# FFN depthwise taps as 32x32 diagonal blocks on TensorE's tiles, in a decoder block of one launch

## The chip, the cores and the metric

One Trainium2 chip runs the program on 8 cores. Each core takes one sequence of the batch (8 x 256 x 256) with all weights, and the cores exchange nothing. The metric is the device time of the slowest core in microseconds. The engines of a core are named as in the profile: PE (TensorE, PEld its weight loads), DVE (VectorE), ACT (ScalarE), POOL (GpSimd) and SP (SyncE, which issues most DMAs).

## The reference

Three sublayers follow each other: two Mamba layers, a cross attention, and an FFN with quantised products and a depthwise convolution over the sequence. Only the last is touched.

```python
def act_quant(x):
    scale = 127.0 / jnp.clip(jnp.max(jnp.abs(x), axis=-1, keepdims=True), 1e-05)
    return jnp.clip(jnp.round(x * scale), -128, 127) / scale

h = bit_linear(x, w1)                          # 256 -> 1024, x by act_quant, w to -1/0/1
h = depthwise_conv1d(h.transpose(0, 2, 1), conv_w, conv_b)   # 3 taps, padding 1, one filter a channel
h = h.transpose(0, 2, 1)
h = jax.nn.silu(h)
return bit_linear(h, w2)                       # 1024 -> 256, h by act_quant: maximum over 1024 channels

x = _layernorm(x + mamba(x)); x = _layernorm(x + xattn(x, ctx)); x = _layernorm(x + ffn(x))
```

## The kernel before

Tokens are worked on in two tiles of 128 (t = 0, 1). The Mamba part visits two layers of two tiles each (four visits), and its last visits overlap with the attention of tile 0. The attention of tile 1 overlaps with the FFN of tile 0, and the FFN of tile 1 comes last. One table, `ORDER`, lists steps by name, for instance `("tap_first", 0)`. Each engine walks the table and issues its own part of every step, so the table is the order of each engine's queue. Semaphores tie the engines together, and an engine works strictly in the order of its queue.

In the FFN the hidden layer lies channel by partition: 1024 channels are KH = 8 chunks of 128 partitions, and `hidden[:, e, :]` holds chunk e over 256 tokens and a zero column at either end. `settled(t)` are the outputs of the convolution that are complete with tile t: 127 tokens for t = 0, 129 for t = 1. The steps for a tile are:

- `linear_1(t, half)` on PE (L1082), `unscale(t, half)` on DVE (L1666): four chunks each, `hidden_ready` counts them.
- Chunks 0 to 3 have their taps on PE: `tap_first(c)` (L1097) for t = 0 and `tap(c)` (L1110) for t = 1 multiply two chunks by 128 x 128 diagonal matrices, three taps that add up in PSUM. ACT takes silu with the bias from PSUM (`silu_first`, L1380; `silu_tapped`, L1397).
- Chunks 4 to 7 have them on ACT and DVE: `middle_tap(t, c)` (L1370) on ACT writes the middle tap and bias, `outer_taps(t, c)` (L1678, L1682) on DVE adds the outer two, and `silu_hidden(t)` (L1389) on ACT takes silu of four chunks.
- `turn_hidden(t, half)` (L1128) turns four chunks on PE, `largest(t, half)` (L1691) on DVE takes the maximum of each token, `scale_first` or `scale_hidden` make the scales, `scale_rows(t)` (L1148, L1152) spreads them over partitions on PE, and `quantise_hidden(t, c)` (L1736, L1739) on DVE rounds. Token 127 belongs to tile 1 and has its own `largest_edge` and `turn_edge`.
- `linear_2(c)` (L1164) is the last product, over both tiles for half of the chunks. `add_ffn(t)` (L1744) and `last_norm(t)` end the kernel.

Between them stand steps of tile 1's attention: `turn_recip`, `spread_recip`, `weigh_values` (L1022, four column strips of PE side by side, one head pair in each), `normalise_o`, `project_o` (L1053), `add_o` (L1622), `root_2` on POOL (L1909), `norm_2`, `quantise`, `turn_tokens` (L1064). `keep_clock(bank, n)` (L731) issues n matmuls with zeros into a bank that nobody reads, where PE would pause.

The 128 x 128 diagonals of chunks 0 to 3 (768 KB) are loaded in the last visit into the tile `conv_diag`, once the Mamba convolution no longer needs it.

Of the kernel before, what the change touches and what calls it, by code (L numbers as in the profile page):

```python
# [76 lines left out]

W_X_IN = 0
# [17 lines left out]
    ("copy_x", 0, 0), ("statistics", 1), ("sort_heads",), ("tap_diagonals", 0, 2), ("convolve", 0, 0), ("copy_x", 0, 1),  # L96
    ("table", 0), ("tap_diagonals", 0, 3), ("convolve", 0, 1), ("root", 1), ("clear_values",), ("sum_weights", 0),
    ("silus", 0), ("project_rows", 0), ("table", 1), ("copy_rows", 0), ("project_dt", 0), ("turn_rows", 0),
    ("spread_rows", 0), ("softplus", 0), ("table", 2), ("scale_x", 0), ("b_diagonals", 0), ("turn_dtx", 0),
    ("copy_spread", 0), ("copy_dtxT", 0), ("mask_off",), ("normalise", 1), ("unit_input", 0, 0),  # L100
    ("unit_decay", 0, 0), ("project_keys",), ("unit_input", 0, 1), ("unit_decay", 0, 1),
    ("unit_input", 0, 2), ("turn_x", 1), ("unit_decay", 0, 2), ("project_values",),
    ("scan", 0, 0), ("copy_keys",), ("scan", 0, 1), ("project_z", 0), ("copy_values",), ("scan", 0, 2),
    ("unit_decay", 0, 3), ("unit_input", 0, 4), ("unit_input", 0, 3), ("unit_decay", 0, 4), ("copy_z", 0),
    ("unit_input", 0, 5), ("skip", 0), ("scan", 0, 3), ("copy_hT", 1), ("mean_weights", 0), ("weigh", 0, 1),
    ("unit_decay", 0, 5), ("scan", 0, 4), ("project_x", 1, 0), ("project_x", 1, 1), ("weigh", 0, 2),
    ("unit_decay", 0, 6), ("invert_mean", 0), ("weigh", 0, 0), ("quantise_weights", 0, 0), ("unit_decay", 0, 7),
    ("unit_input", 0, 6), ("unit_input", 0, 7), ("add_unit", 0, 0), ("copy_x", 1, 0), ("scan", 0, 5),
    ("add_unit", 0, 1), ("copy_x", 1, 1), ("unit_decay", 0, 8), ("convolve", 1, 0), ("quantise_weights", 0, 1),
    ("unit_input", 0, 9), ("unit_decay", 0, 9), ("convolve", 1, 1), ("scan", 0, 6), ("table", 3),  # L110
    ("quantise_weights", 0, 2), ("weigh", 0, 4), ("add_unit", 0, 2), ("silus", 1), ("project_rows", 1),
# [97 lines left out]
    ("invert_sums", 1), ("dve_copy_probs", 1, 5), ("tap_first", 0), ("unscale", 0, 1), ("quantise_weights", 1, 1),  # L209
    ("turn_recip", 1), ("turn_probs", 1, 7), ("copy_recip", 1), ("copy_probs", 1, 6), ("spread_recip", 1),  # L210
    ("copy_probs", 1, 7), ("quantise_weights", 1, 2), ("middle_tap", 0, 2), ("weigh_values", 1, 1),
    ("copy_recip_rows", 1), ("table", 12), ("normalise_o", 1), ("silu_first", 0), ("outer_taps", 0, 2),
    ("project_o", 1), ("middle_tap", 0, 3), ("outer_taps", 0, 3), ("tap_first", 1), ("add_o", 1), ("silu_first", 1),
    ("root_2", 1), ("silu_hidden", 0), ("turn_hidden", 0, 0), ("largest", 0, 0), ("turn_hidden", 0, 1), ("norm_2", 1),
    ("largest", 0, 1), ("quantise", 1), ("turn_tokens", 1), ("scale_first",), ("copy_tokens", 1), ("linear_1", 1, 0),
    ("linear_1", 1, 1), ("unscale", 1, 0), ("scale_rows", 0), ("unscale", 1, 1), ("tap", 0), ("quantise_hidden", 0, 0),
    ("middle_tap", 1, 2), ("middle_tap", 1, 3), ("outer_taps", 1, 2), ("tap", 1), ("silu_tapped", 0),
    ("outer_taps", 1, 3), ("silu_tapped", 1), ("quantise_hidden", 0, 1), ("silu_hidden", 1), ("turn_hidden", 1, 0),
    ("turn_hidden", 1, 1), ("largest_edge",), ("largest", 1, 0), ("turn_edge",), ("largest", 1, 1), ("scale_hidden",),
# [14 lines left out]
def decoder_block(nc, ctx, d):  # L234
# [66 lines left out]
    rows = sb("rows", [P, 3, D])  # L301
    taps = sb("taps", [P, KH, TAPS + 1])
# [46 lines left out]
    ffn_diag = conv_diag[:, 0:KH // 2 * TAPS, :]  # L349
# [142 lines left out]
    tap_mid = sem("tap_mid")  # L492
    tap_low = sem("tap_low")
    hidden_conv_ready = sem("hidden_conv_ready")
# [128 lines left out]
    first_bank = (bank[1], d_bank[0])  # L623
# [26 lines left out]
    with nc.Block() as block:  # L650

        @block.sync
        def _(sp):
# [24 lines left out]
            for v in range(VISITS):  # L678
# [16 lines left out]
                if v == 0:  # L695
# [7 lines left out]
                    sp.dma_start(taps[:, :, :], d["taps"]).then_inc(late_loaded, 16)  # L703
                    sp.dma_start(spread[:, :], d["spread"]).then_inc(late_loaded, 16)
# [19 lines left out]
        def _(pe):  # L724
# [244 lines left out]
            def project_q(t):  # L969

                pe.wait_ge(late_loaded, 80)
# [1024 lines left out]
```

## Time and profile before

| | |
|---|---|
| Time of 3 runs, us | 229.43 median (228.81 to 230.07) |
| The profiled execution: time, us | 229.04 |
| Its span on the slowest core (core 5), us | 227.3 |
| Spans of the cores, us | 211.2 (core 3), 212.5 (core 2), 225.5 to 227.3 (the other six) |
| Granted clock, mean of a core | 0.997 and 0.985 on cores 3 and 2, 0.850 to 0.862 on the others |
| Busy on core 5 | PE 90%, DVE 73%, ACT 67%, POOL 56% |
| Chain that ended last | PE 75%, DVE 11%, ACT 6% |
| Taps on core 5, us | PE 1.56, 1.50 and 2.84 (L1097 twice, L1110) |

The profile is one execution on the slowest core. The span runs from its first to its last instruction, and the time as measured is a little longer. A granted clock of 1.00 is 2.4 GHz. A PE row of 32-bit operands counts each matmul twice, and PE's matmuls are pipelined, so that the next one starts before the row's busy time is over. Weight loads stand under PEld. `<-` in brackets names who ended an engine's idle time.

### The profile page before, as it was taken

What the parts mean: (1) busy time and instruction counts of PE and PEld (TensorE: products, weight loads), DVE (VectorE), ACT (ScalarE), POOL (GpSimd) and SP (SyncE); (2) the same over time, 40 slices, a digit from 0 to 9 for tenths busy, and PEclk for the clock granted to TensorE, in tenths of its full rate; (3) what the DMA queues carried; (4) which work ended last, traced back from release to release, by engine and by line L of the source; (5) the groups of instructions that cost most, each with busy time, mean ns of one, the idle gap of its engine ahead of it and who ended that gap; (6) DMA issues with size and microseconds to landing.
All of it is one profiled execution on the core that took longest, in us unless ns stands there. A gap on an engine that the chain in (4) does not pass through costs nothing.

```text
span 227.3 us, 3854 instructions; the slowest of 8 cores (211.2 to 227.3 us)
## 1 busy us (share of the span) xinstructions
PE 204.8 (90%) x1265; PEld 158.4 (70%) x1265; DVE 166.2 (73%) x282; ACT 152.0 (67%) x446; POOL 127.0 (56%) x164
## 2 busy tenths in 40 slices
PE   4899999998999999899999797899999999987780
PEld 1686779875978987796988586568766646764640
DVE  1144769789979278889944988599757688877955
ACT  2374999799867898688869872699544167641500
POOL 3820575889898858998976787789501200000002
PEclk9999988888888888888888887788888888999998
DMA  6980899479700029000005910000000000000001
GB/s 144 282 255 11 155 270 312 140 205 229 236 5 0 0 54 226 27 0 0 3 3 80 253 66 0 0 0 3 0 0 0 3 0 3 3 0 0 3 0 46
DMA packets 8151, 17.14 MB, mean 75 GB/s; under 512 B 914, under 2 KB 5666, under 8 KB 7492
## 3 DMA queue, kind: packets, MB, share of 16 engines
q1 hardware_dynamic: 7716, 16.60, 27.6%
q10 hardware_dynamic: 416, 0.31, 0.5%
q8 instruction: 10, 0.16, 0.3%
q14 instruction: 9, 0.07, 0.1%
HBM read 16.58 MB, written 0.33 MB: 74 GB/s over the span
## 4 chain that ended last, share of the span: by engine, by line
PE 75%; DVE 11%; ACT 6%; issue 4%; DMA 1%; POOL 1%; POOLq 0%; DVEq 0%; ACTq 0%
PE y_ps L898 13%; PE u_ps L877 9%; PE bank L772 7%; PE bank L756 4%; PE bank L924 3%; PE y_ps L1022 3%; PE y_ps L792 3%; PE y_ps L731 3%; PE bank L996 2%; PE bank L829 2%; PE bank L801 2%; PE u_ps L731 2%; PE bank L1008 2%; ACT c_rows L1333 2%; PE y_ps L857 2%
## 5 line engine op out<-in xcount | busy, mean ns | idle before, releaser
L1871 POOL TENSOR_TENSOR u_sb<-dtx,b_rows 128x512 f32<-128x512 f32 x40 | 52.0, 1305 | 18.7 <-DVE state L1463 9.4
L1895 POOL TENSOR_TENSOR weighted<-state,c_rows 128x512 f32<-128x512 f32 x40 | 51.6, 1297 | 13.0 <-PE y_ps L898 10.2
L1463 DVE TENSOR_TENSOR_SCAN state<-d_ps,u_sb 128x512 f32<-128x512 f32 x40 | 47.9, 1208 | 6.1 <-POOL u_sb L1883 4.3
L1286 ACT ACTIVATE d_ps<-dt,negA 128x127 f32<-128x127 f32 x160 | 48.6, 357 | 2.0 <-DVE state L1463 2.0
L898 PE MATMUL y_ps<-ident,weighted 128*128 128x128 f32 x256 | 41.2, 311 | 0.0
L898 PEld LDWEIGHTS y_ps<-ident,weighted 128*128 128x128 f32 x256 | 34.5, 159 | 4.1 <-issue 1.4
L1909 POOL TENSOR_TENSOR ln_rstd<-ln_var,minus_half 128x1 f32<-128x1 f32 x8 | 4.9, 616 | 56.2 <-DVE ln_var L1548 56.2
L1463 DVE TENSOR_TENSOR_SCAN u_ps<-decay,u_ps 128x512 f32<-128x512 f32 x24 | 29.2, 1219 | 5.4 <-PE u_ps L877 2.3
L877 PE MATMUL u_ps<-b_diag,dtxT 128*128 128x256 f32 x96 | 30.0, 443 | 2.4 <-DVE weighted L1477 1.7
L1286 ACT ACTIVATE decay<-dt,negA 128x127 f32<-128x127 f32 x96 | 30.4, 392 | 0.0
L877 PEld LDWEIGHTS u_ps<-b_diag,dtxT 128*128 128x128 f32 x96 | 19.3, 220 | 8.0 <-DVE weighted L1477 2.4
L1477 DVE TENSOR_TENSOR weighted<-u_ps,c_rows 128x512 f32<-128x512 f32 x24 | 16.2, 677 | 3.8 <-PE y_ps L898 3.8
L772 PE MATMUL bank<-conv_in,conv_diag 128*128 128x128 f32 x128 | 17.4, 299 | 0.0
L772 PEld LDWEIGHTS bank<-conv_in,conv_diag 128*128 128x128 f32 x128 | 17.0, 215 | 0.1
L1190 ACT ACT_TABLE_LOAD x13 | 16.7, 1283 | 0.2
L731 PE MATMUL y_ps<-zero_b 128*128 128x512 bf16 x26 | 9.7, 494 | 1.8 <-POOLq L1784 1.8
L1333 ACT ACTIVATE c_rows<-bank,negmax 128x256 f32<-128x256 f32 x20 | 9.2, 474 | 3.0 <-DVE negmax L1594 3.0
L731 PE MATMUL u_ps<-zero_b 128*128 128x512 bf16 x34 | 9.7, 381 | 0.7 <-DVE amax L1643 0.7
L756 PEld LDWEIGHTS bank<-hT,w_in 128*128 128x128 f32 x64 | 9.8, 237 | 0.7 <-ACT hT L1208 0.3
L756 PE MATMUL bank<-hT,w_in 128*128 128x128 f32 x64 | 10.0, 323 | 0.0
L1594 DVE TENSOR_REDUCE negmax<-bank 128x2 f32<-128x512 f32 x10 | 6.6, 681 | 3.8 <-PE bank L999 3.8
L792 PE MATMUL y_ps<-w_mix,hT 128*128 128x512 f32 x16 | 8.9, 684 | 0.5 <-issue 0.5
(252 smaller groups left out, 348.7 us busy)
## 6 DMA issues: line engine op xcount, KB each, us to landing
c_rows<-bc_rows_dram SPq DMA_DIRECT2D x4, 1024.0 KB, 10.1
state<-in_ffn_w SPq DMA_DIRECT2D x2, 1024.0 KB, 13.4
b_rows<-bc_rows_dram SPq DMA_DIRECT2D x2, 640.0 KB, 6.0
w_mix<-in_w_mix SPq DMA_DIRECT2D x2, 512.0 KB, 10.3
w_out<-in_w_out SPq DMA_DIRECT2D x2, 512.0 KB, 14.8
conv_diag<-in_tap_diag SPq DMA_DIRECT2D x1, 1024.0 KB, 13.1
b_rows<-bc_rows_dram SPq DMA_DIRECT2D x2, 384.0 KB, 7.1
conv_diag<-in_ffn_diag SPq DMA_DIRECT2D x1, 768.0 KB, 12.5
```

The lines of the kernel that those rows point to most:

```text
L731: pe.matmul(free[:, :], zero_b[:, :], four, start=True, stop=True)
L756: mm = pe.matmul(half_bank(half)[:, e % 2 * W:(e % 2 + 1) * W], w_in[layer(v)][:, k * E + e * P:k * E + (e + 1) * P], hT[:, k, :], start=( ...
L772: mm = pe.matmul(half_bank(half)[:, e % 2 * W:(e % 2 + 1) * W], conv_diag[:, e * CONV + c, :], conv_in[layer(v)][:, e, tile(v) * W + c:til ...
L792: mm = pe.matmul(y_ps[v % 2][:, :], hT[:, k, :], w_mix[layer(v)][:, W_Z + k * E:W_Z + (k + 1) * E], start=(k == 0), stop=(k == KD - 1))
L877: mm = pe.matmul(u_ps[g % 2][:, e * 2 * W:(e + 1) * 2 * W], dtxT[v % 2][:, (chunk(s) + e) * P:(chunk(s) + e + 1) * P], b_diag[v % 2][:, 2 ...
L898: mm = pe.matmul(y_ps[v % 2][:, (chunk(s) + e) * P:(chunk(s) + e + 1) * P], weighted[g % RING][:, e, n, :], ident[:, :], start=False, stop ...
L1190: act.preload_act_table_set(TABLES[k])
L1286: a = nc.scalar.activation(hold(g)[0][:, e, n, 1:], dt[v % 2][:, chunk(s) + e, 1:], ACT.Exp, scale=negA[layer(v)][:, chunk(s) + e, k:k + 1])
L1463: nc.vector.tensor_tensor_scan(into, decays, u, 0.0, ALU.mult, ALU.add).then_inc(scanned, 1)
L1477: nc.vector.tensor_tensor(weighted[g % RING][:, :, :, :], scans(g), c_rows[v % 2][:, 2 * pair(s):2 * pair(s) + 2, :].unsqueeze(1).to_broad ...
L1871: nc.gpsimd.tensor_tensor(u_sb[g % INPUTS][:, :, :, :], dtx[v % 2][:, chunk(s):chunk(s) + 2, :].unsqueeze(2).to_broadcast([P, 2, 2, W]), b ...
L1895: nc.gpsimd.tensor_tensor(weighted[g % RING][:, :, :, :], state[:, slot(s), :, :].rearrange("p (e n) l -> p e n l", e=2), c_rows[v % 2][:, ...
```

## The change

All eight chunks get their taps on PE, on tiles of 32 rows by 32 columns. A diagonal 128 x 128 matrix has only four 32 x 32 blocks that aren't zero, so a chunk and tap is four small matmuls. `taps_of(t, c)` issues 48 of them for four chunks: chunks e and e + 2 alternate, and the second of each pair (`turn` = 1) puts row strip i on column strip i + 1, so that eight tiles are in use and each PSUM bank gets, from each row strip, another 32 partitions. Its channels come out moved by 32 partitions, which the order of `ffn_w2`'s rows and of the bias makes good. The steps `middle_tap`, `outer_taps` and `silu_hidden` are gone. ACT takes silu with bias from PSUM for all chunks (`silus_of`), four instructions a step. The diagonals are 384 KB, in a tile of their own, and are loaded in the first visit among `late_loaded`.

In the table, `tap_first(0)` moves behind `spread_recip(1)`, the first tile's `largest` behind the second tile's `quantise`, both `quantise_hidden(0, .)` ahead of `tap(0)`, and `largest_edge` behind `largest(1, 0)`. Two pairs of keep-clock matmuls go with the old branch of `turn_hidden`. `linear_2` now signals after each token tile of its second half, and `add_ffn(t)` waits for t + 1.

```diff
@@ ORDER
-    ("invert_sums", 1), ("dve_copy_probs", 1, 5), ("tap_first", 0), ("unscale", 0, 1), ("quantise_weights", 1, 1),
+    ("invert_sums", 1), ("dve_copy_probs", 1, 5), ("unscale", 0, 1), ("quantise_weights", 1, 1), ("turn_recip", 1),
...
+    ffn_diag = sb("ffn_diag", [P, KH * TAPS, TILE])
...
-    ffn_diag = conv_diag[:, 0:KH // 2 * TAPS, :]
...
-    first_bank = (bank[1], d_bank[0])
+    def tap_bank(t, e):
+
+        return ([bank[1], y_ps[0]] + d_bank + [bank[1], u_ps[1]])[2 * t + e // 2]
...
                     sp.dma_start(taps[:, :, :], d["taps"]).then_inc(late_loaded, 16)
+                    sp.dma_start(ffn_diag[:, :, :], d["ffn_diag"]).then_inc(late_loaded, 16)
...
-                if v == VISITS - 1:
-
-                    sp.wait_ge(conv_ready, 2 * VISITS)
-                    sp.dma_start(ffn_diag, d["ffn_diag"]).then_inc(tap_diag_loaded, 16)
...
+            def taps_of(t, c):
+
+                at = settled(t)
+                for odd in range(2):
+                    for k in range(TAPS):
+                        for i in range(GRID):
+                            for turn in range(2):
+                                e, j = c * KH // 2 + 2 * turn + odd, (i + turn) % GRID
+                                rows_of = slice(i * TILE, (i + 1) * TILE)
+                                mm = pe.matmul(tap_bank(t, e)[j * TILE:(j + 1) * TILE, tap_at(t, e)],
+                                               ffn_diag[rows_of, e * TAPS + k, :], hidden[rows_of, e, at.start + k:at.stop + k],
+                                               start=(k == 0), stop=(k == TAPS - 1))
+                return mm
...
             def tap(c):
 
-                pe.wait_ge(tap_diag_loaded, 32)
                 wait_copied(PAIRS * TILES)
-                pe.wait_ge(hidden_ready, 2 * TILES - 1)
...
+                pe.wait_ge(hidden_ready, 2 * TILES - 1 + c)
+                pe.wait_ge(silu_ready, 2)
+                if c:
+                    pe.wait_ge(peak_step, 1)
+                taps_of(TILES - 1, c).then_inc(tapped, 1)
...
-                elif half:
-                    pe.wait_ge(hidden_conv_ready, KH)
-                    keep_clock(u_ps[0], 2)
...
-                mm.then_inc(y_ready, 1)
+                    if c:
+                        mm.then_inc(y_ready, 1)
...
+            def silus_of(t, c):
+
+                for e in range(c * KH // 2, (c + 1) * KH // 2):
+                    a = nc.scalar.activation(y[:, e, settled(t)], tap_bank(t, e)[:, tap_at(t, e)], ACT.Silu,
+                                             bias=taps[:, e, TAPS:TAPS + 1])
+                a.then_inc(silu_ready, 1)
...
-                ve.wait_ge(y_ready, 2)
+                ve.wait_ge(y_ready, t + 1)
```

On PE, around the weighing of tile 1's values, the queue before reads as follows (line, instruction, out and in, size, count; `recip` belongs to `turn_recip`, `pT,vx` to `weigh_values`, `zero_b` to keep-clock):

```order
L1097 MATMUL bank<-state,conv_diag 128x127 x6
L1035 MATMUL bank<-ident,recip 16x128
L1008 MATMUL d_ps<-ident,c_rows 128x128 x4
L1044 MATMUL bank<-recipT,spread 128x128 x2
L731 MATMUL u_ps<-zero_b 128x512 x2
L1022 MATMUL y_ps<-pT,vx 32x128 x16
```

And the same place now, with the first two rows of the 48 small matmuls, which alternate to the block's end:

```order
L1035 MATMUL bank<-ident,recip 16x128
L1008 MATMUL d_ps<-ident,c_rows 128x128 x4
L1044 MATMUL bank<-recipT,spread 128x128 x2
L731 MATMUL u_ps<-zero_b 128x512 x2
L1097 MATMUL bank<-state,ffn_diag 32x127
L1097 MATMUL y_ps<-state,ffn_diag 32x127
```

The block moved from ahead of the recip chain to behind it, directly ahead of `weigh_values`.

On DVE, from the weights' last quantising to the second tile's quantising, the queue before reads (`xc` is `normalise_o`, `b_rows<-y_ps` is `add_o`, `first_peak` is `largest(0, .)`):

```order
L1615 TENSOR_TENSOR xc<-y_ps,xc 128x256
L1678 SCALAR_TENSOR_TENSOR state<-state,taps 128x127 x2
L1682 SCALAR_TENSOR_TENSOR state<-state,taps 128x127 x2
...
L1622 TENSOR_TENSOR b_rows<-y_ps,b_rows 128x256
...
L1548 TENSOR_SCALAR ln_var<-ln_mean 128x1
L1691 TENSOR_REDUCE first_peak<-u_ps 127x1
L1552 TENSOR_SCALAR b_rows<-b_rows,ln_mean,ln_rstd 128x256
L1691 TENSOR_REDUCE first_peak<-y_ps 127x1
L1643 TENSOR_REDUCE amax<-b_rows 128x1
```

And now (the file's lines have shifted: `add_o` is L1606, `norm_2` L1536, `quantise` L1627 to L1637, `largest` L1660):

```order
L1599 TENSOR_TENSOR xc<-y_ps,xc 128x256
L1606 TENSOR_TENSOR b_rows<-y_ps,b_rows 128x256
...
L1532 TENSOR_SCALAR ln_var<-ln_mean 128x1
L1536 TENSOR_SCALAR b_rows<-b_rows,ln_mean,ln_rstd 128x256
L1627 TENSOR_REDUCE amax<-b_rows 128x1
...
L1637 TENSOR_SCALAR zs<-dt 128x256
L1660 TENSOR_REDUCE first_peak<-u_ps 127x1
L1660 TENSOR_REDUCE first_peak<-y_ps 127x1
```

The eight outer taps are gone from ahead of `add_o`, and both maxima of tile 0 stand behind the quantising of tile 1's tokens.

On ACT, from the end of tile 0's silus to the queue's end, before (`hidden` and `y` are parts of `state`, `sp_ln` and `sp_exp` belong to `copy_tokens`):

```order
L1389 ACTIVATE state<-state 128x4x127
L1360 ACTIVATE sp_ln<-y_ps 128x256
L1362 ACTIVATE sp_exp<-y_ps 128x128
L1370 ACTIVATE state<-state,taps 128x129 x4
L1397 ACTIVATE state<-d_ps,taps 128x129 x4
L1389 ACTIVATE state<-state 128x4x129
```

And now:

```order
L1370 ACTIVATE state<-d_ps,taps 128x127 x4
L1363 ACTIVATE sp_ln<-y_ps 128x256
L1365 ACTIVATE sp_exp<-y_ps 128x128
L1370 ACTIVATE state<-d_ps,taps 128x129 x4
L1370 ACTIVATE state<-bank,taps 128x129 x2
L1370 ACTIVATE state<-u_ps,taps 128x129 x2
```

Eight silus from PSUM, two steps of four, stand where four middle taps, four silus and one wide silu stood.

## Rows read from the trace of the kernel before

**Rows 1.** Head of the page.
```profile
span 227.3 us, 3854 instructions; the slowest of 8 cores (211.2 to 227.3 us)
```

**Rows 2.** Busy us of each engine, PE clock, DMA share and GB/s, 200 to 215 us.
```profile
200.00:215.00 15.00, 11.74 (x93) 9.10 (x90) 12.31 (x39) 5.48 (x16) 0.55 (x1) 1.00 0.00 1
```

**Rows 3.** Timeline of PE: start, us busy, instruction, count, idle before and releaser.
```profile
193.79 1.56 PE L1097 MATMUL bank<-state,conv_diag 128*128 128x127 f32 x12
195.18 0.27 PE L1035 MATMUL bank<-ident,recip 128*16 128x128 f32 x1
...
196.51 0.60 PE L731 MATMUL u_ps<-zero_b 128*128 128x512 bf16 x2
197.05 1.08 PE L1022 MATMUL y_ps<-pT,vx 128*32 128x128 f32 x32
198.06 0.82 PE L731 MATMUL u_ps<-zero_b 128*128 128x512 bf16 x3
198.72 1.09 PE L1053 MATMUL y_ps<-wq_wo,xc 128*128 128x256 f32 x4
...
200.29 1.50 PE L1097 MATMUL d_ps<-state,conv_diag 128*128 128x127 f32 x12
202.71 0.68 PE L1128 MATMUL u_ps<-ident,state 128*127 128x128 f32 x4 [0.92 <-ACT state L1380]
203.22 0.59 PE L731 MATMUL u_ps<-zero_b 128*128 128x512 bf16 x2
...
206.50 0.49 PE L1064 MATMUL y_ps<-sp_exp,ones 128*128 128x128 f32 x2 [0.48 <-DVE sp_exp L1650]
...
209.71 2.84 PE L1110 MATMUL d_ps<-state,conv_diag 128*128 128x129 f32 x24
213.27 0.66 PE L1128 MATMUL bank<-ident,state 128*128 128x128 f32 x4 [0.72 <-ACT state L1397]
...
220.27 1.04 PE L1164 MATMUL u_ps<-ffn_wq,state 128*128 128x256 bf16 x8
```

**Rows 4.** Windows of line L1022, then of L996: busy us and counts in flight, PE, PEld.
```profile
197.06:197.09 0.03, 0.03 (x4) 0.03 (x7) 1.00 0.00 0
...
181.00:181.10 0.10, 0.10 (x4) 0.10 (x4) 0.81 0.00 0
```

**Rows 5.** Timeline of DVE, same columns as PE's.
```profile
193.73 0.25 DVE L1608 RECIPROCAL recip<-sums 128x16 f32<-128x16 f32 x1 [0.30 <-ACT c_rows L1333]
...
201.26 0.42 DVE L1622 TENSOR_TENSOR b_rows<-y_ps,b_rows 128x256 f32<-128x256 f32 x1
...
204.03 0.40 DVE L1552 TENSOR_SCALAR b_rows<-b_rows,ln_mean,ln_rstd 128x256 f32<-128x256 f32 x1
...
204.95 0.41 DVE L1643 TENSOR_REDUCE amax<-b_rows 128x1 f32<-128x256 f32 x1
...
214.83 0.69 DVE L1691 TENSOR_REDUCE peak<-y_ps 128x1 f32<-128x512 f32 x1
...
221.34 0.48 DVE L1744 SCALAR_TENSOR_TENSOR dt<-u_ps,factor,b_rows 128x256 f32<-128x256 f32 x1 [1.43 <-PE u_ps L1164]
```

**Rows 6.** Timeline of ACT, same columns.
```profile
195.49 0.27 ACT L1348 ACTIVATE recipT<-bank 16x128 f32<-16x128 f32 x1 [1.80 <-PE bank L1035]
...
201.83 0.62 ACT L1380 ACTIVATE state<-d_ps,taps 128x127 f32<-128x127 f32 x2 [1.39 <-PE d_ps L1097]
...
212.59 0.63 ACT L1397 ACTIVATE state<-d_ps,taps 128x129 f32<-128x129 f32 x2 [0.38 <-PE d_ps L1110]
```

**Rows 7.** Timeline of POOL, same columns, 200 to 204 us.
```profile
202.62 0.55 POOL L1909 TENSOR_TENSOR ln_rstd<-ln_var,minus_half 128x1 f32<-128x1 f32 x1 [19.53 <-DVE ln_var L1548]
```

**Rows 8.** SP's queue and POOL at the second visit; DMA size and us to landing.
```profile
45.40 0.34 SPq L684 DMA_DIRECT2D b_rows<-bc_rows_dram  x1
...
56.18 2.71 POOL L1871 TENSOR_TENSOR u_sb<-dtx,b_rows 128x512 f32<-128x512 f32 x2
...
b_rows<-bc_rows_dram SPq DMA_DIRECT2D x2, 640.0 KB, 6.0
```

More of the change, by code:

```diff
@@ L75 @@
 TABLES = (SILU, SOFTPLUS, EXP) * VISITS + (SILU,)
+TILE = 32
+GRID = P // TILE
 W_X_IN = 0
@@ L95 @@
     ("tap_diagonals", 0, 0), ("negative_A", 0), ("project_x", 0, 0), ("tap_diagonals", 0, 1), ("project_x", 0, 1),
[L96 to L99, printed above, removed]
@@ L106 @@
[L106 to L110, printed above, removed]
@@ L112 @@
+    ("table", 3), ("quantise_weights", 0, 2), ("weigh", 0, 4), ("add_unit", 0, 2), ("silus", 1), ("project_rows", 1),
     ("weigh", 0, 3), ("silu_z", 0), ("scan", 0, 7), ("unit_input", 0, 8), ("copy_rows", 1), ("weigh", 0, 5),
@@ L213 @@
[L213 to L217, printed above, removed]
@@ L1088, in tap_first @@
             def tap_first(c):
-                pe.wait_ge(tap_diag_loaded, 32)
-                wait_copied(PAIRS + (4, 7)[c])
+                pe.wait_ge(late_loaded, 96)
+                wait_copied(PAIRS + (4, 8)[c])
                 pe.wait_ge(edges_ready, 1)
-                pe.wait_ge(hidden_ready, 1)
-                n = P - 1
-                for e in (2 * c, 2 * c + 1):
-                    for k in range(TAPS):
-                        mm = pe.matmul(first_bank[c][:, e % 2 * n:(e % 2 + 1) * n], ffn_diag[:, e * TAPS + k, :],
-                                       hidden[:, e, k:k + n], start=(k == 0), stop=(k == TAPS - 1))
@@ L1099, in tap_first @@
-                mm.then_inc(first_tapped, 1)
+                pe.wait_ge(hidden_ready, 2)
+                taps_of(0, c).then_inc(first_tapped, 1)
             def tap(c):
-                pe.wait_ge(tap_diag_loaded, 32)
                 wait_copied(PAIRS * TILES)
-                pe.wait_ge(hidden_ready, 2 * TILES - 1)
-                at = settled(TILES - 1)
-                n = at.stop - at.start
-                for e in (2 * c, 2 * c + 1):
-                    for k in range(TAPS):
-                        mm = pe.matmul(d_bank[c][:, e % 2 * n:(e % 2 + 1) * n], ffn_diag[:, e * TAPS + k, :],
-                                       hidden[:, e, at.start + k:at.stop + k], start=(k == 0), stop=(k == TAPS - 1))
@@ L1362, in copy_tokens @@
                 nc.scalar.activation(factor_row[:, t, :], y_ps[t][:, P:2 * P], ACT.Copy).then_inc(factor_row_ready, 1)
-            def middle_tap(t, c):
-                act.wait_ge(late_loaded, 80)
-                act.wait_ge(hidden_ready, 2 * t + c // 2 + 1)
-                at = settled(t)
-                for e in (2 * c, 2 * c + 1):
-                    nc.scalar.activation(y[:, e, at], hidden[:, e, at.start + 1:at.stop + 1], ACT.Identity,
-                                         bias=taps[:, e, TAPS:TAPS + 1], scale=taps[:, e, 1:2]).then_inc(tap_mid, 1)
+            def silus_of(t, c):
[3 more added lines that the diff above has]
+                a.then_inc(silu_ready, 1)
             def silu_first(c):
@@ L1950, in lay_out @@
     each = np.arange(P)
+    hidden_order = np.concatenate([e * P + (each - e // 2 % 2 * TILE) % P for e in range(KH)])
     def on_diagonal(a):
```

95 lines of the change are left out of this document (40 added, 55 removed).

## The prediction

> **What bounds the kernel now.** First the page's head: the profiled execution spans 227.3 us on its slowest core; it was timed at 229.04 us, so 1.7 us lie around the span [rows 1]. Then one window over the stretch where most of the change sits: from 200 to 215 us PE is busy for 11.7 us and DVE for 12.3, the clock stands at 1.00, the 2.4 GHz level [rows 2]. No engine alone is the bound there, they take turns; so I laid the timelines of PE, DVE and ACT side by side from 193 us on. Ahead of that no compute engine's order changes.
>
> What to see: PE runs without a break from its taps at 193.79 through the recip turn (195.18), the weighing of values (197.05) and the output projection (198.72) [rows 3]. Then come the turns: PE's taps from 200.29, ACT's silu at 201.83, PE's turn at 202.71, DVE's work until PE's L1064 at 206.50; again taps at 209.71, silus that end at 213.22, a turn at 213.27, DVE's maxima at 214.83, and DVE's last sums from 221.34 [rows 3, 5, 6]. Two pieces of DVE's queue stand badly: add_o starts at 201.26 although its product (198.72 + 1.09) was there at 199.81, since eight outer taps stand before it; and the first tile's maxima stand around the second tile's norm (204.03) and before its quantising (204.95) [rows 3, 5].
>
> **What a tap block costs after.** A 32-bit matmul leaves two records (6 matmuls read x12). A block is now 48 matmuls of 127 or 129 columns, 96 records, on 8 of 16 tiles. At full width a record costs 1.39 / 12 = 0.116 us, from 193.79 to 195.18 [rows 3]. The weighing of values uses four column strips: its 32 records take 1.01 us (197.05 to 198.06), which is eight rounds of four at 0.116 and 0.08 over; shortly after its start four matmuls and seven weight loads are under way within 0.03 us [rows 3, 4]. Four row strips start together as well, in L996 [rows 4]. So tiles run side by side in each direction. Both at once, with two streams in one row strip, stand nowhere in this trace. The bounds: eight together make 12 rounds, 1.34 us (0.112 each); four together 24 rounds, 2.7 us. I take 1.34, as the strip rows are nearest and show no loss, and 0.10 for each change between kinds of tile. Before, a block of half as many channels took 1.39 and about 1.34.
>
> The Trainium skill (TensorEngine Tiling, "Restrictions and Gotchas") has a rule against this: different row tiles "cannot access same PSUM bank simultaneously". Here the four row strips write one bank, though each another 32 partitions of it. If that cost time, two matmuls would run together, and the sum would be that of the third rival.
>
> **The sum** (us of the span, before to after).
> - Weighing of values, 197.05 to 197.45. The first block moves behind the recip chain. turn_recip then waits only for DVE's reciprocal (193.73 + 0.25 [rows 5]) and a weight load, 0.16 together with the signal: 194.14 for 195.18. The chain over ACT's copy (195.49) and the keep-clock matmuls (196.51) comes 1.04 earlier [rows 3, 6], the block starts at 196.01, and 1.34 + 0.10 make 197.45: +0.40. hidden_ready 2 adds no wait: it is DVE's second operation behind that reciprocal, done well before 196.01.
> - add_o, 201.26 to 200.25: the product ends at 199.81 + 0.40. The root on POOL ends 1.91 after add_o's start (202.62 + 0.55 [rows 7]), the norm takes 0.45 with its wait, quantising to the diagonal 1.55 (204.95 to 206.50): diagonal at 204.2.
> - L1064, 206.50 to 205.18: PE is late now. The second block runs from 200.29 + 0.40 + 0.10 = 200.79 to 202.13, its last result lands 0.25 later, ACT takes four silus instead of two (0.26 apart, the last 0.36 [rows 6]): 202.41 + 1.15 = 203.56. PE follows 0.25 behind as at 202.71, then the turn 0.51 and four keep-clock matmuls of 0.22: 205.18 [rows 3]. Its weight load of 0.11 is now hidden, which makes 1.43 in effect. DVE's maxima of tile 0 fall between 204.3 and the tokens' product and are covered by it; with no cover they would cost their 2 x 0.68.
> - Taps of tile 1, 209.71 to 208.38 (-1.43 + 0.10). Two blocks 2.68, result 0.25, silus 1.15: ACT ends at 212.50. PE starts 0.05 behind it as at 213.27 and the turned half is there 0.66 later: the last maximum of a half at 213.25 for 214.83, -1.58 [rows 3, 5, 6]. Eight outer taps on DVE and four middle ones on ACT were on this path; quantising tile 0 takes their place on DVE without a break and is done before the first turned half (211.9).
> - y_ready comes for each token tile. The first sum waits for four of the last eight products, 0.11 each (220.27, x8 in 1.04 [rows 3]): 221.34 becomes 0.43 earlier. From there DVE is the bound, since the second sum stands right behind the first's moments and its product is there by then [rows 5].
>
> Sum: -1.58 - 0.43 = -2.0 us. The profiled execution would be 227.0; its time lies 0.4 under the median of the runs (229.43), so I predict 227.4.
>
> **Costed at nothing.** The diagonals' load moves from the last visit's place in SP's queue to the first's. Its 384 KB, at the 640 KB in 6.0 us of b_rows, put at most 3.6 us in front of the second visit's b_rows. That is issued at 45.40, lands near 51.4 and is first read at 56.18 [rows 8]: 4.8 us of cover, beyond which every us would count. The load that goes was waited for by nobody. ACT's table load moves up with copy_recip_rows, beside PE's first block. Four keep-clock matmuls go; PE's new pauses around the turns (0.3 and 0.9 us) are close to the 0.72 before 213.27 [rows 3], through which the clock held.
>
> **Rivals.**
> 1. Half the tiles together: a row strip takes one stream at a time. 24 rounds, 2.7 us a block, 1.3 more, and all four blocks are on the path by the steps above: +5.2 - 2.0 = +3.2, 232.6. It decides from 0.5 us a block on (1.84 us, 19 ns a record). For it: no row shows two streams in one row strip of a 32x32 tile. Against: in the weighing of values four streams cross all rows at once at no loss. Chance 0.17.
> 2. A part of that: records go in sets of four, first halves and then second halves, so a set of eight matmuls needs some 0.27 instead of 0.22: 1.63 a block, 4 x 0.3 more: -0.8, 228.6. For it: L996 and the weighing of values both start in fours [rows 4]. Against: they have only four tiles to start. Chance 0.17.
> 3. Two together: 48 rounds, 5.3 us a block, +16 - 2.0: 243. L996's four strips write four banks, so the trace doesn't exclude it. Chance 0.02.
> 4. The blocks are as I say, but the clock falls to 1.2 GHz in the thinner tail. Some 3 us of PE on the chain behind 210 would take twice as long: +3 - 2.0 = +1.0, 230.4. Against: the tail keeps its other keep-clock matmuls. Chance 0.04.
>
> The forecast has 0.60.
>
> **Numbers.** Faster by over 0.5% (under 228.28; half a per cent is about what a measurement of this kernel can tell) 0.61, within 0.5% 0.19, slower 0.20. The range of 226.3 to 230.4 leaves out rivals 1 and 3, 0.19. The forecast's own is 226.6 to 228.1 (blocks of 1.25 to 1.5 us).
>
> **What would show it.** Each block x96, the next matmul 1.35 to 1.5 us after its start; the counterpart of L1064 1.3 earlier and that of L1128's last turn 1.6 earlier against an unchanged front; DVE idle ahead of tile 1's maxima, waiting for PE; the last two sums without a wait between them. It would be wrong if a block takes 1.8 us or more, if ACT's four silus aren't 0.26 apart, or if anything ahead of 193 us moves.

## The result, and the profile after: slower, by two pauses that no wait explains

The changed kernel takes 231.15 us (median of 20 runs, 229.18 to 234.57) where the kernel before takes 229.55 on the same chip (20 runs): 1.6 us more by the medians, 1.3 by the ratio of 1.0055 (95% interval 1.0035 to 1.0075). The forecast was 227.4, faster. The profiled execution (231.27 us) has this head, TensorE clock and instruction queues; `q8 instruction` had 10 packets and 0.16 MB before.

```profile
span 229.4 us, 4496 instructions; the slowest of 8 cores (223.1 to 229.4 us)
...
PEclk9999988888888888888888888888888889999798
...
q8 instruction: 12, 0.20, 0.4%
q14 instruction: 9, 0.07, 0.1%
```

The program has 642 instructions more than before [rows 1]; all of them and some more are TensorE's, whose matmul records went from 1265 to 1599, each with a weight load of its own. Up to the recip chain the order of the steps holds: the turn of the reciprocals no longer stands behind a block of taps, and the first block's records start at 195.63. Then this stands in PE's timeline (start, us busy, instruction, count, idle before and what ended it):

```profile
197.14 0.84 PE L1022 MATMUL y_ps<-pT,vx 128*32 128x128 f32 x18
198.71 0.64 PE L1022 MATMUL y_ps<-pT,vx 128*32 128x128 f32 x14 [0.73 <-issue]
199.28 0.39 PE L731 MATMUL u_ps<-zero_b 128*128 128x512 bf16 x1
...
212.64 0.42 PE L1097 MATMUL d_ps<-state,ffn_diag 32*32 32x129 f32 x7 [1.82 <-issue]
```

The weighing of values was one row of 32 records [rows 3]; now it breaks off after 18 of them and goes on 0.73 us later. The third block of taps breaks off after 89 of its 96 records, for 1.82 us. Both are put down to "issue": TensorE waited for nothing that the profile shows. The chain of waits has the same two pieces, and what they delay:

```profile
197.21 0.77 PE y_ps L1022 x18
197.98 0.73 issue
198.71 0.64 PE y_ps L1022 x14
...
209.37 1.46 PE d_ps L1097 x89
210.83 1.82 issue
212.64 0.42 PE d_ps L1097 x7
```

The windows (us, busy and count of PE, PEld, DVE, ACT, POOL, then the granted clock, DMA share, GB/s) show what else happened:

```profile
195.60:197.10 1.50, 1.50 (x97) 1.31 (x96) 1.47 (x2) 1.32 (x2) 0.00 (x0) 1.00 0.05 11
201.60:203.10 1.50, 1.50 (x98) 1.30 (x97) 0.77 (x4) 0.00 (x0) 0.55 (x1) 1.00 0.00 0
...
210.80:212.60 1.80, 0.03 (x3) 0.00 (x0) 0.71 (x2) 0.00 (x0) 0.00 (x0) 1.00 0.00 0
212.60:215.20 2.60, 2.56 (x104) 2.11 (x104) 0.00 (x0) 1.15 (x4) 0.00 (x0) 0.69 0.02 6
```

The first two blocks of 96 records do take 1.5 us each. In the pause neither PE nor PEld works. The stretch after it, the third block's last seven records and the whole fourth block, needs 2.6 us at a granted clock of 0.69, a mean of the 2.4 and the 1.2 GHz level; records that start in the slow part last 0.42 us instead of 0.27. On core 0 the same stretch, behind a pause 0.3 us shorter, ran at 1.00 in 1.6 us:

```profile
212.30:213.90 1.60, 1.59 (x103) 1.49 (x102) 0.00 (x0) 1.11 (x4) 0.00 (x0) 1.00 0.05 10
```

So the clock is a second loss, on some cores of some executions. In this profile core 5 alone drops to the lower level behind its pause.

At the end the gain of the last sums is there, the rest isn't: DVE's first sum waits 0.99 us instead of 1.43 [rows 5], but starts at 223.46 instead of 221.34.

```profile
216.28 0.69 DVE L1660 TENSOR_REDUCE peak<-bank 128x1 f32<-128x512 f32 x1 [4.74 <-PE bank L1130]
...
217.38 0.69 DVE L1660 TENSOR_REDUCE peak<-y_ps 128x1 f32<-128x512 f32 x1 [0.33 <-PE y_ps L1130]
...
223.46 0.48 DVE L1713 SCALAR_TENSOR_TENSOR dt<-u_ps,factor,b_rows 128x256 f32<-128x256 f32 x1 [0.99 <-PE u_ps L1166]
```

**Where the pauses stand.** Counting TensorE's instructions in order (matmuls, weight loads, semaphore instructions), the pauses come ahead of number 2492 and number 3004 on every core on which there is one: 512 apart. From one start to the next, the third block's is 1.8 to 2.1 us on seven cores and 0.75 on core 4; the other is 1.0 us on three cores (core 5's 0.73 is its idle part), 0.7 on one, 0.5 on one and under 0.45 on three. The packets of queue q8 give the rest. Each is 16 KB, and they come once in 256 of TensorE's instructions. For core 5, from the trace's records (us; a piece is 256 instructions):

```
piece starts at no.   entered   packet for next piece   landed    next piece starts   after landing
2236                  193.75    195.94                  197.14    198.71              1.57  (pause)
2492                  198.71    201.06                  202.05    204.69              2.64
2748                  204.69    209.97                  211.17    212.65              1.48  (pause)
3004                  212.65    214.11                  215.02    221.73              6.71
```

Core 4 shows the same from the other side. It has no first pause, and there the packet went out at the piece's entry (190.91, entered 190.95) and not 2.1 to 2.8 us behind it as on the other seven; its second packet came 3.8 us behind the entry instead of 5.3, and its second pause is the short one.

That made theory A: TensorE's own code comes in pieces of 256 instructions, the next is asked for only after the last is entered, its first instruction runs no sooner than 1.2 to 1.6 us after the packet has landed, and the tile blocks use up 192 instructions in 1.5 us. Theory B: the pauses come from the change between tiled and full matmuls, or from PSUM banks that the tiles share. Theory C: the lower clock is a cost of its own. Theory D came up after the first runs: the added dummies themselves help.

### The profile page after: what moved, and what is told of

The parts are those of the page before. It is cut to its first block, busy times and chain, and to the rows that moved or that the text cites. A ratio compares the mean times of both kernels' runs of the same rounds, so it can differ in the third digit from the quotient of the medians.

```text
span 229.4 us, 4496 instructions; the slowest of 8 cores (223.1 to 229.4 us)
## 1 busy us (share of the span) xinstructions
PE 207.0 (90%) x1599; PEld 158.8 (69%) x1599; DVE 162.1 (71%) x266; ACT 150.0 (65%) x444; POOL 126.8 (55%) x164
## 4 chain that ended last, share of the span: by engine, by line
PE 75%; DVE 8%; ACT 7%; issue 5%; DMA 1%; POOL 1%; POOLq 0%; ACTq 0%; DVEq 0%
PE y_ps L898 12%; PE u_ps L877 9%; PE bank L772 7%; PE bank L756 4%; ACT c_rows L1336 3%; PE bank L924 3%; PE y_ps L792 3%; PE y_ps L1022 3%; PE u_ps L731 3%; PE y_ps L731 3%; PE bank L996 2%; PE bank L829 2%; PE bank L801 2%; PE bank L1008 2%; PE d_ps L1097 1%
## 5 line engine op out<-in xcount | busy, mean ns | idle before, releaser
L898 PE MATMUL y_ps<-ident,weighted 128*128 128x128 f32 x256 | 40.6, 308 | 0.0
L756 PEld LDWEIGHTS bank<-hT,w_in 128*128 128x128 f32 x64 | 10.4, 250 | 0.7 <-ACT hT L1211 0.3
L756 PE MATMUL bank<-hT,w_in 128*128 128x128 f32 x64 | 10.7, 339 | 0.0
L1370 ACT ACTIVATE state<-d_ps,taps 128x127 f32<-128x127 f32 (+1 forms) x8 | 2.3, 369 | 10.7 <-PE d_ps L1097 10.7
L731 PE MATMUL u_ps<-zero_b 128*128 128x512 bf16 x32 | 8.9, 380 | 0.0
```

The lines of the kernel that those rows point to most:

```text
L731: pe.matmul(free[:, :], zero_b[:, :], four, start=True, stop=True)
L756: mm = pe.matmul(half_bank(half)[:, e % 2 * W:(e % 2 + 1) * W], w_in[layer(v)][:, k * E + e * P:k * E + (e + 1) * P], hT[:, k, :], start=( ...
L898: mm = pe.matmul(y_ps[v % 2][:, (chunk(s) + e) * P:(chunk(s) + e + 1) * P], weighted[g % RING][:, e, n, :], ident[:, :], start=False, stop ...
```

## Experiments

Every ratio is against the kernel before, run on the same chip in the same job. Where no interval stands, the runs were too few for one, and the medians are given.

**64x64 tiles: half the instructions, the same rounds.** One line; the rest of the code follows from it (the diagonals' load doubles to 768 KB).

```diff
-TILE = 32
+TILE = 64
```

> The same taps on 64x64 blocks instead of 32x32: the result is the same, a block of taps is 24 matmuls (48 records) instead of 48 (96), and TensorE's whole program is 384 instructions shorter. Theory A (TensorE runs out of code: it takes its program in pieces of 256 instructions, 16 KB each, and in the profile of the changed kernel the two unexplained pauses, 0.7 us in the weighing of values and 1.8 us in the third block of taps, stand at the same instruction in all eight cores, 512 instructions apart): both pauses are gone, as the ends of pieces now fall some 50 instructions into the second block and some 20 into the fourth, each with over 5 us since the one before. A block still takes 1.35 to 1.5 us if the four tiles run together. Time 227.4 to 228.2 us against 231.15 of the changed kernel and 229.55 of the one before. Theory B (the pauses come from the change between tiled and full matmuls, or from the PSUM banks that the tiles share): pauses of 0.7 and 1.8 us stay behind the first and in the third block, 230.5 to 231.5. Theory C (the fourth block's lower clock is a cost of its own, not a consequence of the pause): pauses gone but records of the last block still at 0.42 us, about 228.8.

Measured: 227.08 us, ratio 0.9916 (0.9890 to 0.9942). No pause is left on any core. From the first block in PE's timeline of core 7, the slowest:

```profile
196.92 0.27 PE L1097 MATMUL bank<-state,ffn_diag 64*64 64x127 f32 x1
196.93 0.27 PE L1097 MATMUL y_ps<-state,ffn_diag 64*64 64x127 f32 x1
196.94 0.27 PE L1097 MATMUL bank<-state,ffn_diag 64*64 64x127 f32 x1
196.94 0.27 PE L1097 MATMUL y_ps<-state,ffn_diag 64*64 64x127 f32 x1
197.03 0.27 PE L1097 MATMUL bank<-state,ffn_diag 64*64 64x127 f32 x1
...
198.01 1.08 PE L1022 MATMUL y_ps<-pT,vx 128*32 128x128 f32 x32
```

Four start within 0.02 us, the next four 0.11 later: twelve rounds, 1.27 us from the first record to the last, with half the records. The weighing of values is one row again, and no core's clock falls in the blocks, so theory C is out: the low clock came with the pause. Theory A holds as far as this goes, but fewer records are also fewer tiles and changes, so B wasn't out yet. The time is 0.3 us under the 227.4 to 228.2 expected.

**The same taps, the pieces shifted.** The work is untouched; small matmuls ahead of the first data move every later instruction on in the count (32 of them in shift64, 14 in shift28):

```diff
             keep_clock(y_ps[1], 6)
+            for _ in range(32):
+                pe.matmul(y_ps[1][:, 0:16], zero_b[:, :], zero_b[:, 0:16], start=True, stop=True)
```

> The changed kernel with 32 small matmuls (64 instructions) added on TensorE at its very start, where it waits for the first data until 6.5 us. Theory A (code in pieces of 256 instructions): every end of a piece falls 64 instructions earlier in the work. Now one falls 180 of 192 instructions in the fourth block, some 2 us after the one before it, inside the third (116 in). The pause in the third block after 89 of 96 matmuls is gone or moved to matmul 57 or 58, and a new one of about 2 us stands in the fourth block at about matmul 90; the pause in the weighing of values is gone or moved into the first block at matmul 84. Time 230 to 232. Theory B (tile modes, banks, or a wait for data): the pauses stay after the same matmuls (the 18th of the weighing of values and the 89th of the third block) with the same lengths, 231.15 give or take 0.3.

Measured: 228.51 us beside 229.14 for before. The two pauses are gone, and a new one of 1.2 to 1.8 us stands in the fourth block, after 184 of the last two blocks' 192 records, on every core. PE's timeline of core 2:

```profile
209.94 0.27 PE L1097 MATMUL u_ps<-state,ffn_diag 32*32 32x129 f32 x1
211.22 0.27 PE L1097 MATMUL bank<-state,ffn_diag 32*32 32x129 f32 x1 [1.01 <-issue]
```

It comes ahead of number 3260 in the count, which is 2492 + 3 x 256. Theory A named this place, near matmul 90 of the block (88 of its 96 records are through); it was off in the first block, where it left a pause open and none came, and in the time, for which it had 230 to 232. Nothing that the instructions do has changed, so B is out.

> The changed kernel with 14 small matmuls (28 instructions) added on TensorE at its very start. Theory A: the ends of pieces fall 28 instructions earlier: pauses stand 4 or 5 matmuls into the weighing of values (after the fifth) and after the 75th or 76th matmul of the third block, and the 1.8 us of the second can be shorter, since the piece before it is entered earlier (203 instead of 204.7 us); time 229.5 to 231.5. Theory B: pauses after the same matmuls as in the changed kernel, 231.15 give or take 0.3.

Measured: 226.31 us, ratio 0.9889 (0.9842 to 0.9935). 28 instructions that compute nothing turn the slower kernel into one faster than before, by 2.8 us of the medians in these four runs (2.1 to 2.4 in the repeat below), and no pause is left. Theory A's expectation was wrong here: it put pauses 28 instructions earlier, and 229.5 to 231.5 us. The packets tell why. In the repeat of this kernel below (core 3) the piece that starts at 2236 runs from 192.24, and its successor is asked for at 191.31 already; in the changed kernel that was 193.75 and 195.94. The one at 2748 runs from 201.35, ahead of both turns, and its successor is asked for at 202.09; in the changed kernel, 204.69 and 209.97. Twenty-eight instructions are little work, but across waits they are microseconds, and the dense stretch then meets a piece that has long landed.

**A burst by itself.** 320 tile matmuls (1280 instructions) without a wait behind all of TensorE's work in the kernel before, then 256 full bf16 ones. Their results go nowhere.

```diff
+            for r in range(40):
+                for i in range(4):
+                    for turn in range(2):
+                        j = (i + turn) % 4
+                        pe.matmul((bank[1], d_bank[0])[turn][j * 32:(j + 1) * 32, 0:P - 1], ones[i * 32:(i + 1) * 32, 0:32],
+                                  ones[i * 32:(i + 1) * 32, 0:P - 1], start=True, stop=True)
+            for r in range(256):
+                pe.matmul(bank[1][:, 0:P], zero_b[:, :], zero_b[:, :], start=True, stop=True)
```

> The kernel before with 320 fp32 matmuls of 32x32 tiles (640 records, 1280 instructions) with no wait in them, behind all of TensorE's work, and behind these 256 full bf16 matmuls of 128 columns (512 instructions); nothing uses their results, and the total time says nothing. Theory A: the small ones run at 15 to 16 ns a record in stretches of 128 records (256 instructions), with a pause after each stretch, so that a stretch and its pause take 4 to 5 us; the pauses stand 128 records apart. In the full matmuls (about 55 to 60 ns each, 7 us for 128) there is none. Theory B (the pauses need a change of mode or a bank that is read): 640 records in 9.6 to 10.5 us with no pause over 0.3 us.

Measured, PE's timeline on core 1, and its row of waits (waited for: us in total, times, longest):

```profile
225.56 0.26 PE L1186 MATMUL bank<-ones 32*32 32x127 f32 x1 [1.59 <-issue]
...
229.29 0.26 PE L1186 MATMUL bank<-ones 32*32 32x127 f32 x1 [1.73 <-issue]
...
233.02 0.26 PE L1186 MATMUL bank<-ones 32*32 32x127 f32 x1 [1.73 <-issue]
...
236.74 0.26 PE L1186 MATMUL bank<-ones 32*32 32x127 f32 x1 [1.73 <-issue]
```

```profile
PE bank L1186 <- issue: 6.8, 4, 1.7
```

256 instructions and a pause take 3.73 us, three times over (3.45 to 4.0 over the cores; the expectation had 4 to 5). That is 14.6 ns an instruction in the long run, where a block of taps takes 6.9 (191 instructions in 1.32 us). The period is made of about 1.15 us from a piece's entry to the packet, 1.2 for the packet, and 1.4 until the piece runs (entered 225.56, packet 226.70, landed 227.86, next 229.29). In the full matmuls, 28 ns an instruction (256 in 7.15 us), the row of waits has nothing. In this stretch tiles, banks and mode are the same from end to end and nothing is waited for, yet the pauses stand 256 instructions apart, each ending 1.2 to 1.6 us behind a packet's landing. With shift64 this settles that the pause belongs to the supply of code, and needs no change of mode, no wait and no second engine.

**Controls: are the dummies themselves worth something?**

> Control: the kernel before with the same 14 small matmuls (28 instructions) at TensorE's start that took the changed kernel from 231.15 to 226.3 us. Theory A (the 28 instructions only move the ends of the code pieces out of a dense stretch): the kernel before has no dense stretch and no pause for code at its ends of pieces, so nothing changes: ratio 0.997 to 1.003. Theory D (the dummies themselves help, by an earlier or higher clock, or the start is 0.6 us earlier with them): 0.990 to 0.996.

Measured: 229.22 us beside 228.99. The 28 instructions do nothing for the kernel before.

> The changed kernel with 128 small matmuls of one 32x32 tile (256 instructions, one whole piece) at TensorE's start, before its first data are there. Theory A: the ends of the pieces stand at the same instructions of the work as in the changed kernel, so the pauses are back: after the 18th matmul of the weighing of values and after the 89th of the third block, 1.8 to 2.1 us; ratio 1.003 to 1.010. Theory D (added instructions help by themselves): at or under shift28's 226.3 us, ratio 0.987 to 0.992.

Its dummies are of one 32x32 tile, 128 of them. Measured: 233.11 us, ratio 1.015 (1.0088 to 1.0212), over the 1.003 to 1.010 named. A whole piece more, and both pauses are back on every core: 0.4 to 1.0 us behind the 18th record of the weighing, 1.5 to 2.1 behind the 89th of the third block (core 3: `x4` are the first of the seven that are left):

```profile
214.15 0.43 PE L1097 MATMUL d_ps<-state,ffn_diag 32*32 32x129 f32 x4 [1.82 <-issue]
```

Its window behind the pause:

```profile
214.10:217.00 2.90, 2.85 (x103) 2.75 (x102) 0.00 (x0) 1.15 (x4) 0.00 (x0) 0.52 0.02 6
```

Three cores drop to the 1.2 GHz level behind the pause here, 1, 3 and 4; core 3's mean is 0.52. Over this profile and the changed kernel's, that makes four of the seven cores whose pause was 2.1 us, and none of the nine with a shorter one. Most of the rest of the 2 us over the changed kernel is a later start: the first block begins at 195.5 to 197.8 us over the cores, for 192.9 to 196.1. The dummies have a part in it, as they were meant to fit ahead of the first data and don't. On core 3 they run past 8 us, and the first product stands behind them (7.8 to 8.0 us over the cores, 5.8 to 7.4 in the changed kernel):

```profile
4.51 3.58 PE L1174 MATMUL y_ps<-zero_b 32*32 32x16 bf16 x128
8.02 0.69 PE L743 MATMUL bank<-ident,xn 128*128 128x128 f32 x2
```

So the time of this control holds up to 2 us of the dummies' own, and what it shows is the place of the pauses. Added instructions don't help by themselves: theory D is out.

> The taps in 64x64 tiles and the 28 added instructions together. With both the ends of the pieces stand well apart from dense stretches. Theory A: no pause is left to remove in tile64, so this is tile64 again, 227.1 us, ratio 0.990 to 0.993. Theory D (the 28 dummies gain 0.8 us by themselves at the start): 226.3 us or less, ratio 0.986 to 0.989.

Measured: 226.97 us, ratio 0.9893 (0.9836 to 0.9950). The interval spans both expectations; with the control above it needs no D, but alone it wouldn't tell.

**64x64 tiles, with a piece's end at the third block.** 58 tile matmuls at the start, so that a piece begins with the third block:

> The taps in 64x64 tiles, and 58 small matmuls (116 instructions) at TensorE's start, chosen so that an end of a code piece falls exactly where the third block of taps begins, the worst place: the next end is 256 instructions on. Theory A: third and fourth block together are 192 instructions, so the next end lies 64 instructions behind them, with the last turns and maxima between; no pause anywhere, 226.8 to 227.4 us, ratio 0.988 to 0.993, as tile64 without them. If the place of the ends matters with 64x64 tiles too (pieces are asked for later than their entry), a pause of 0.5 us or more stands in the tail, 227.6 to 229.

Measured: 227.02 us, ratio 0.9913 (0.9889 to 0.9936), the same as without, and no pause. So shift28 is a lucky alignment, while the 64x64 tiles ran alike at all three placements tried (tile64, tile64_28 and this one): the two blocks of tile 1 are 192 instructions together, under one piece. A placement at which a late request, as the changed kernel's, meets an end inside these blocks was not among the three.

**The parts of the change, in the kernel without pauses** (shift28 with one part undone; the repeat is their base).

> The changed kernel with 28 instructions added at the start once more, in more rounds and beside the two kernels that undo parts of it: ratio 0.986 to 0.991, and under before by 2.0 us (the prediction's sum) to 2.8 us (its first measurement).

Measured: 226.78 us, ratio 0.9910 (0.9882 to 0.9938): 2.4 us under before by the medians, 2.1 by the ratio, which is close to the prediction's 2.0.

```diff
-    ("root_2", 1), ("turn_hidden", 0, 0), ("turn_hidden", 0, 1), ("norm_2", 1), ("quantise", 1), ("largest", 0, 0),
-    ("largest", 0, 1), ("turn_tokens", 1),
+    ("root_2", 1), ("turn_hidden", 0, 0), ("largest", 0, 0), ("turn_hidden", 0, 1), ("norm_2", 1), ("largest", 0, 1),
+    ("quantise", 1), ("turn_tokens", 1),
```

> The changed kernel with 28 instructions added at the start (no pauses), and the first tile's two maxima put back before and after the second norm on VectorE's row, ahead of the quantising. The prediction booked the move inside the 1.3 us that the product of the maxima (L1064) comes earlier, of which the two reductions are about 0.6 us on VectorE. If the move carries that, 226.9 to 227.2 us; if VectorE has the room anyway, 226.3.

Measured: 228.66 us, ratio 0.9984 (0.9961 to 1.0006), 1.7 us over the base by the two ratios, much more than the 0.6 to 0.9 named. DVE's timeline on core 1:

```profile
199.31 0.42 DVE L1608 TENSOR_TENSOR b_rows<-y_ps,b_rows 128x256 f32<-128x256 f32 x1 [1.29 <-PE y_ps L1053]
...
202.03 0.69 DVE L1662 TENSOR_REDUCE first_peak<-u_ps 127x1 f32<-127x512 f32 x1 [1.44 <-PE u_ps L1130]
202.64 0.40 DVE L1538 TENSOR_SCALAR b_rows<-b_rows,ln_mean,ln_rstd 128x256 f32<-128x256 f32 x1
203.52 0.69 DVE L1662 TENSOR_REDUCE first_peak<-y_ps 127x1 f32<-127x512 f32 x1 [0.47 <-PE y_ps L1130]
...
205.35 0.28 DVE L1636 TENSOR_SCALAR sp_exp<-ident,factor 128x128 f32<-128x128 f32 x1
```

The norm stands behind a maximum that waits for PE's turned half, 1.44 us, then the amax behind the next, 0.47. From add_o to the diagonal it is 6.04 us; in the base it is 3.63 (199.69 to 203.32, rows below). The expectation counted what the reductions take and not what they wait for. Now that the taps are all on TensorE, DVE reaches the maxima before the turned halves are there. Without the move, most of the change's gain would be lost.

```diff
-                    if c:
-                        mm.then_inc(y_ready, 1)
+                mm.then_inc(y_ready, 1)
```

> The changed kernel with 28 instructions added at the start (shift28, without pauses), and the last product's semaphore raised once behind both tiles as in the kernel before. The prediction's term: the first sum waits 0.43 us longer again, 226.7 us; rival: DVE's wait for the first sum is not on the path that sets the end, 226.3.

(The first sum then waits for 2 again.) Measured: 227.71 us beside 228.99, over the 226.7 named; no interval, and too few runs to size a term of 0.4 us. It can be read from the wait, 1.43 us as before the change, against 0.99 with it:

```profile
218.85 0.48 DVE L1714 SCALAR_TENSOR_TENSOR dt<-u_ps,factor,b_rows 128x256 f32<-128x256 f32 x1 [1.43 <-PE u_ps L1166]
```

Undoing the move of the load took the buffer, its place in SP's queue and the count of its semaphore back:

```diff
-                    sp.dma_start(ffn_diag[:, :, :], d["ffn_diag"]).then_inc(late_loaded, 16)
...
+                if v == VISITS - 1:
+                    sp.wait_ge(conv_ready, 2 * VISITS)
+                    sp.dma_start(ffn_diag, d["ffn_diag"]).then_inc(tap_diag_loaded, 16)
```

> The changed kernel with 28 instructions added at the start (no pauses), and the diagonals loaded late into the first stage's buffer, as in the kernel before, instead of early into their own. The prediction cost the move of the DMA at nothing: 226.3 us, ratio 0.985 to 0.991. Rival: the early transfer delays the others beside it: 0.3 us or more faster here.

Measured: 227.45 us (4 runs, 226.61 to 232.33) beside 229.19, no pause in its trace. None of the four is under the base's lowest, 226.30, so nothing speaks for the rival; whether the early load gains or costs a few tenths can't be told from this.

## Why the prediction was wrong

The forecast was 2.0 us faster, and it was 1.6 us slower (1.3 by the ratio). The step that failed is the first line of the sum and every line that uses a block: a block was priced by what the array does with it (12 rounds, 1.34 us, which it does), and nowhere was it asked whether TensorE gets its instructions at that rate. It doesn't at two places, which cost 1.0 and 2.1 us on core 5. No rival had it either. Rivals 1 to 3 tied a bad end to how many tiles run together, from 1.84 us a block on, and the blocks without a pause stayed at 1.5. "Costed at nothing" lists a DMA that moves, but not the DMA that grew: q8 from 10 packets to 12.

The Trainium skill (Runtime: NRT & Kernel Launch, "Instruction fetch mechanics") says that the code comes in 16 KiB blocks of 256 instructions over a DMA queue of the sequencer, and that this is hidden since instructions are dispatched more slowly than blocks arrive. The trace agrees on the blocks: 16 KB packets, 256 instructions apart. It doesn't on the hiding: a tile block uses an instruction in 6.9 ns, and the burst got them at 14.6 ns.

All other steps can be read in shift28b, which is the changed kernel without the pauses. Its front is 0.59 us earlier than that of before; I take this from the last long DVE operation ahead of the change, first in DVE's timeline of the kernel before, then in the timelines of DVE, PE and ACT of shift28b (core 3):

```profile
195.03 1.22 DVE L1528 TENSOR_SCALAR state<-state 128x2048 f32<-128x2048 f32 x1
```

```profile
194.44 1.22 DVE L1514 TENSOR_SCALAR state<-state 128x2048 f32<-128x2048 f32 x1
...
196.83 1.08 PE L1022 MATMUL y_ps<-pT,vx 128*32 128x128 f32 x32
...
199.69 0.43 DVE L1608 TENSOR_TENSOR b_rows<-y_ps,b_rows 128x256 f32<-128x256 f32 x1 [1.29 <-PE y_ps L1053]
...
203.32 0.28 DVE L1636 TENSOR_SCALAR sp_exp<-ident,factor 128x128 f32<-128x128 f32 x1
...
204.57 0.38 PE L1064 MATMUL y_ps<-sp_exp,ones 128*128 128x128 f32 x2
...
207.76 1.60 PE L1097 MATMUL d_ps<-state,ffn_diag 32*32 32x129 f32 x96
...
211.35 0.63 ACT L1372 ACTIVATE state<-u_ps,taps 128x129 f32<-128x129 f32 x2
...
211.41 0.69 DVE L1662 TENSOR_REDUCE peak<-bank 128x1 f32<-128x512 f32 x1 [1.40 <-PE bank L1130]
212.73 0.69 DVE L1662 TENSOR_REDUCE peak<-y_ps 128x1 f32<-128x512 f32 x1 [0.55 <-PE y_ps L1130]
...
218.81 0.48 DVE L1715 SCALAR_TENSOR_TENSOR dt<-u_ps,factor,b_rows 128x256 f32<-128x256 f32 x1 [0.99 <-PE u_ps L1166]
```

With 0.59 added to shift28b and 0.28 to the changed kernel (the same operation starts at 194.75 there):

| step | predicted | without pauses | the changed kernel | late by |
|---|---|---|---|---|
| weighing of values | 197.45 | 197.42 | 197.42 | 0.0 |
| add_o | 200.25 | 200.28 | 201.39 | 1.1 |
| L1064 | 205.18 | 205.16 | 206.38 | 1.2 |
| taps of tile 1 | 208.38 | 208.35 | 209.57 | 1.2 |
| ACT's last silu ends | 212.50 | 212.57 | 216.66 | 4.2 |
| last maximum of a half | 213.25 | 213.32 | 217.66 | 4.4 |
| first sum | 219.33 | 219.40 | 223.74 | 4.4 |

- Without pauses every step of the table is within 0.07 us. Added up again from its own terms, the chain from the taps of tile 1 to the last maximum comes to 213.17 and not 213.25, a slip no larger than that. That eight tiles run together in both directions was right. A block with the change of kind behind it took 1.52 us ahead of the weighing and 1.43 between the third and the fourth, for the 1.44 assumed.
- The rule on banks that the prediction took from the Trainium skill (TensorEngine Tiling (Array Packing), "Restrictions and Gotchas") cost no time here: different row tiles write one PSUM bank in these blocks, each another 32 partitions of it, and eight records start within 0.05 us.
- "DVE idle ahead of tile 1's maxima": it is, 1.40 us without pauses, 4.74 with them. So this sign of being right came in a kernel that was slower. The others did tell, once the two fronts are lined up: L1064 came 0.1 us earlier and not 1.3, the last turn 3.4 later and not 1.6 earlier, and the third block took 3.6 us to the next one's start, past the 1.8 named as a sign of being wrong.
- The moved maxima were folded into L1064 and said to be covered. The 1.3 us is right, but maxima_back shows that the move carries it: with the maxima unmoved the kernel takes 1.7 us more.
- y_ready: 0.44 of the predicted 0.43.
- Rival 4, the clock, was set at +3 from a thinner tail. The clock did fall, but behind the pause, and for 0.9 us: in the profiled execution core 5 takes 20.1 us from its third block to its end, core 0 18.9, both with the pause. Of these 1.2 us the longer pause is 0.3, and the clock the other 0.9, on one core of the eight.
- The sum on core 5: 1.2 us to the third block (1.0 of it the first pause itself, between two starts), 2.1 from the second pause, 0.9 from the clock: 4.2 of the 4.4.

What stays open is why a piece is at times asked for long after the one before it was entered: about 1.15 us in the burst, but 5.3 us in the piece from 2748 of the changed kernel on seven cores (3.8 on core 4). A wait stands 28 instructions into that piece, at number 2776. In shift256 it stands at the same place of its piece, and the request was as late (5.2 to 5.4 us); in shift28b it stands at 56, and the request came after 0.7 to 2.8 us. No run isolates this wait.

The version to keep is the one with 64x64 tiles: 227.0 to 227.1 us in three measurements, ratios of 0.989 to 0.992, at the three places of the pieces tried.

## What to carry to other kernels

- Count an engine's instructions, not only its busy time, before cutting work into more and smaller operations. TensorE's weight loads count. In a long dense burst 256 of them took 3.7 us however fast the array could go. In a kernel the count alone doesn't say whether a pause comes: pieces that met one took 3.1 to 3.8 us with it in shift64, 4.3 to 5.0 at the changed kernel's first pause and 6.6 to 8.0 at its second, where the next piece was asked for late. Such a pause is labelled "issue", and stands where a dense stretch crosses the end of a piece.
- If the pause stands at the same instruction on all cores, and a few dummies at the start of the program move it, it is the supply of code. Any edit upstream can then gain or lose microseconds without touching what it seems to touch, so compare versions at more than one alignment. Look where the dummies end: 14 small matmuls fitted ahead of the first data here, 128 didn't.
- Prefer the largest tile that keeps the array as full: 64x64 gave the same 12 rounds as 32x32 with half the instructions, for diagonals of 768 KB instead of 384.

## What the runs showed of the hardware

- TensorE's code comes in pieces of 256 instructions, 16 KB. A packet takes 0.9 to 1.5 us around the pauses (up to 2.0 elsewhere in the program), and 1.2 to 1.6 us pass between its landing and the first instruction where TensorE is waiting for it. Over all cores and runs, a piece was asked for between 4.4 us before the entry of the piece ahead of it and 9.8 us after, never several ahead.
- Sets of eight 32x32 tiles and of four 64x64 tiles start within 0.05 us and repeat every 0.11 us; 96 records in 1.32 us, 48 in 1.27.
- A pause of 2.1 us was followed by the 1.2 GHz level on four of seven cores of two profiles (means of 0.69 and 0.52 over the stretches shown), one of 0.75 to 1.8 us on none of nine. In the burst, with pauses of 1.5 to 2.3 us, one core of eight fell.
